# Halves and quarters for the last ten adjacency tiles of a two-layer graph network on eight cores

**Profiler page.** How to read it: one execution, slowest core, us unless ns; L and a number is a source line. 1 busy time by engine, 2 the same in 40 slices (tenths; PEclk the granted TensorE clock), 3 DMA queues, 4 the chain that set the end, 5 groups by cost and what they waited for, 6 DMA issues and landing times. The chain is left out here.

```text
span 833.8 us, 14175 instructions; the slowest of 8 cores (827.8 to 833.8 us)
## 1 busy us (share of the span) xinstructions
PE 656.1 (79%) x5440; PEld 546.4 (66%) x5440; DVE 569.9 (68%) x1367; ACT 209.7 (25%) x455; POOL 25.8 (3%) x31
## 2 busy tenths in 40 slices
PE   4997757657679788897978968877887879878896
PEld 3886545545558677776766757765666768657685
DVE  6865548677776768677586676757556577767766
ACT  5682108667530201101020010201101020112222
POOL 0000000000000000000000000000000000200000
PEclk9999998989999999999999999999999999999999
DMA  8999999999999999999999999999999999999993
GB/s 269 338 339 342 329 340 346 340 335 334 341 317 322 336 339 340 338 331 338 338 336 333 327 334 337 332 340 337 332 328 340 333 339 329 339 332 329 342 342 125
DMA packets 38495, 273.86 MB, mean 328 GB/s; under 512 B 4273, under 2 KB 4658, under 8 KB 5554
## 3 DMA queue, kind: packets, MB, share of 16 engines
q1 hardware_dynamic: 38450, 273.30, 97.5%
HBM read 272.76 MB, written 0.52 MB: 328 GB/s over the span
## 5 line engine op out<-in xcount | busy, mean ns | idle before, releaser
L1010 PE MATMUL agg_ps<-h,eq 128*128 128x258 f16 x4032 | 505.0, 280 | 152.8 <-PEq L346 128.9
L1010 PEld LDWEIGHTS agg_ps<-h,eq 128*128 128x128 f16 x4032 | 391.0, 100 | 254.1 <-issue 164.5
L730 DVE TENSOR_SCALAR eq<-adj_in 128x2048 f16<-128x2048 int32 (+1 forms) x259 | 315.0, 1217 | 221.9 <-DMA adj_in<-in_adj 216.6
L1053 PE MATMUL strip_ps<-y,prob 128*128 (+1 forms) x1024 | 127.0, 277 | 4.3 <-issue 2.2
L1053 PEld LDWEIGHTS strip_ps<-y,prob 128*128 128x128 f32 x1024 | 119.4, 192 | 7.8 <-issue 4.5
L468 ACT ACTIVATE agg_raw<-agg_ps 128x258 f32<-128x258 f32 x63 | 23.7, 386 | 366.4 <-PE agg_ps L1010 364.9
L860 DVE SCALAR_TENSOR_TENSOR prob<-r_row,g_col,mask 128x1024 f32<-128x1024 f32 (+3 forms) x67 | 82.7, 1236 | 3.0 <-ACT g_col L539 0.8
L457 ACT ACTIVATE gt<-adj_in,cst 128x2048 uint8<-128x2048 int32 x32 | 63.5, 1998 | 47.8 <-DMA adj_in<-in_adj 47.7
L413 POOL TENSOR_TENSOR head<-head,a_and_b 128x512 f32<-128x512 f32 x16 | 20.2, 1262 | 686.5 <-DVE head L759 627.1
L759 DVE SCALAR_TENSOR_TENSOR head<-agg_raw,scale_deg,head 128x128 f32<-128x128 f32 x126 | 36.8, 347 | 1.5
L486 ACT ACTIVATE log_var<-mean_var,cst 128x4 f32<-128x4 f32 (+2 forms) x21 | 6.2, 297 | 119.4 <-DVE mean_var L768 119.4
(11 more groups left out here) (120 smaller groups left out, 227.4 us busy)
## 6 DMA issues: line engine op xcount, KB each, us to landing
adj_in<-in_adj SPq DMA_DIRECT2D x254, 1024.0 KB, 9.5
head<-in_x SPq DMA_DIRECT2D x3, 1024.0 KB, 17.3
adj_in<-in_adj SPq DMA_DIRECT2D x3, 512.0 KB, 8.9
head<-in_x SPq DMA_DIRECT2D x1, 640.0 KB, 4.9
head<-in_x SPq DMA_DIRECT2D x1, 512.0 KB, 6.8
adj_in<-in_adj SPq DMA_DIRECT2D x2, 256.0 KB, 8.2
out_rows<-adj_in SPq DMA_DIRECT2D x2, 192.0 KB, 2.0
out_rows<-adj_in SPq DMA_DIRECT2D x1, 128.0 KB, 1.8
```

Of the source, the lines that this page charges most:

```text
L730: nc.vector.tensor_scalar(eq[:, g % EQ_RING, part], adj_in[:, g % ADJ_RING, part], 1.0, None, ALU.is_equal).then_inc(eq_made if g < CHUNKS ...
L1010: mm = nc.tensor.matmul(agg_ps[:, bank, 0:HW], rows, h[:, j, 0:HW], start=first, stop=last)
L1053: mm = nc.tensor.matmul(strip_out(i), prob[:, n % PROB_RING, i * P:(i + 1) * P], y[:, rows, :], start=(n == 0 and i % PER_BANK == 0), stop ...
```

**Starting point.**

- median of 3 runs: 837.44 us (834.84 to 837.64)
- the profiled execution's own time: 835.57 us
- its span on the slowest core (core 1): 833.8 us
- spans of the 8 cores: 827.8 to 833.8 us
- granted TensorE clock, mean of each core: 0.966 to 0.980
- busy: PE, PEld, DVE, ACT: 79%, 66%, 68%, 25%
- DMA, mean over the span: 328 GB/s, 273.86 MB

**Reference program.**

```python
h = relu(layernorm(x))                       # x: 8192 x 128, adj: 8192 x 8192 int32, symmetric
a = (adj == 1)
x = x + (a @ h / sum(a, axis=1)) @ W0.T + b0
h = relu(layernorm(x))
wh = h @ W1
e = leaky_relu(wh @ a1 + (wh @ a2).T, 0.2)
e = where(adj > 0, e, -9e15)
x = x + elu(softmax(e, axis=-1) @ wh)
```

**Change tried.** The last ten tiles (steps 246 to 255) are now all loaded in pieces: 246 to 254 as two halves, 255 as a half and two quarters. Each piece is stored in device memory as one contiguous block, its 128 rows one behind the other. The first half of a tile waits for the landing of all of the tile two before it, the second half for that of the first half of the tile before: each half waits for the half three places ahead. The second half of 255 is two quarters: the first waits for the first half of 254, the other for the second half of 254. VectorE still compares steps 246 to 253 with one instruction each, which waits for both halves.

```diff
--- before.py
+++ after.py
@@ -33,6 +33,15 @@
 X_CUTS = [2, 4, 8, 12]
 LEAK = 0.2
 LN_EPS = 1e-5
+SMALL_LOADS = 10
+
+
+def load_cuts(g, steps, tile):
+
+    if g == steps - 1:
+        return [0, tile // 2, tile // 4 * 3, tile]
+    return [0, tile // 2, tile] if g >= steps - SMALL_LOADS else [0, tile]
+
 LIFT = 36.0
 HW_TOP = 16384.0
 TINY = 1e-30
@@ -51,7 +60,8 @@
     TJ = (x.shape[0] // (P * D) - 2) // BLOCKS
     STEPS = adj.shape[0]
     TILE = adj.shape[2]
-    CUTS = {STEPS - 2: [0, TILE // 2, TILE], STEPS - 1: [0, TILE // 2, TILE // 4 * 3, TILE]}
+    CUTS = {g: load_cuts(g, STEPS, TILE) for g in (STEPS - 2, STEPS - 1)}
+    HALVED = range(STEPS - SMALL_LOADS, STEPS - 2)
     LATE_PIECES = [(g, i) for g in CUTS for i in range(1, len(CUTS[g]) - 1)]
     BLK = TJ * P
     CHUNKS = BLOCKS
@@ -261,6 +271,7 @@
         x_loaded = [sem(f"x_loaded{q}") for q in range(len(X_PARTS))]
         adj_loaded = [sem(f"adj_loaded{r}") for r in range(ADJ_RING)]
         piece_loaded = {(g, i): sem(f"piece{i}_of_step{g}_loaded") for g, i in LATE_PIECES}
+        half_loaded = {g: sem(f"second_half_of_step{g}_loaded") for g in HALVED}
         out_stored = sem("out_stored")
         fills_made = sem("fills_made")
         ident_made = sem("ident_made")
@@ -333,6 +344,8 @@
         def adj_wait(engine, g):
 
             engine.wait_ge(adj_loaded[g % ADJ_RING], 16 * (g // ADJ_RING + 1))
+            if g in HALVED:
+                engine.wait_ge(half_loaded[g], 16)
 
         def own_steps_upto(g):
             return len([s for s in OWN_STEPS if s <= g])
@@ -377,13 +390,26 @@
                 if g >= ADJ_RING:
                     sp.wait_ge(eq_made, g - ADJ_RING + 1)
                     limit = min([n for n in LIMIT_FROM if g >= LIMIT_FROM[n]], default=ADJ_RING)
+                    if g >= HALVED[0]:
+                        limit = 2
                     if limit < ADJ_RING:
                         adj_wait(sp, g - limit)
                     if own_steps_upto(g - ADJ_RING):
                         sp.wait_ge(gt_made, own_steps_upto(g - ADJ_RING))
-                for i, (lo, hi) in enumerate(zip(cuts_of(g), cuts_of(g)[1:])):
-                    loaded = adj_loaded[g % ADJ_RING] if i == 0 else piece_loaded[g, i]
-                    sp.dma_start(adj_in[:, g % ADJ_RING, lo:hi], adj[g][:, lo:hi]).then_inc(loaded, 16)
+                if g < HALVED[0]:
+                    sp.dma_start(adj_in[:, g % ADJ_RING, :], adj[g]).then_inc(adj_loaded[g % ADJ_RING], 16)
+                    continue
+                cuts = load_cuts(g, STEPS, TILE)
+                for i, (lo, hi) in enumerate(zip(cuts, cuts[1:])):
+                    loaded = adj_loaded[g % ADJ_RING]
+                    if i == 1:
+                        sp.wait_ge(adj_loaded[(g - 1) % ADJ_RING], 16 * ((g - 1) // ADJ_RING + 1))
+                    if i == 2:
+                        sp.wait_ge(piece_loaded[g - 1, 1], 16)
+                    if i >= 1:
+                        loaded = half_loaded[g] if g in HALVED else piece_loaded[g, i]
+                    piece = adj[g].rearrange("p f -> (p f)")[lo * P:hi * P].rearrange("(p f) -> p f", p=P)
+                    sp.dma_start(adj_in[:, g % ADJ_RING, lo:hi], piece).then_inc(loaded, 16)
             for b in range(STRIP_BANKS):
                 lo, hi = strip_tiles(b)
                 sp.wait_ge(out_made, b + 1)
@@ -1194,8 +1220,12 @@
             ordered[b] = np.concatenate(parts)
         parts = np.split(rows[order].transpose(1, 0, 2, 3), X_CUTS, axis=1)
         parts[0] = np.concatenate([weights, parts[0].reshape(P, -1)], axis=1)
-        in_maps.append({"in_x": np.concatenate([part.reshape(-1) for part in parts]),
-                        "in_adj": ordered.reshape(BLOCKS * BLOCKS, P, tj * blk), **shared})
+        steps = ordered.reshape(BLOCKS * BLOCKS, P, tj * blk)
+        for g in range(len(steps) - SMALL_LOADS, len(steps)):
+            cuts = load_cuts(g, len(steps), tj * blk)
+            pieces = [steps[g][:, lo:hi].reshape(-1) for lo, hi in zip(cuts, cuts[1:])]
+            steps[g] = np.concatenate(pieces).reshape(P, tj * blk)
+        in_maps.append({"in_x": np.concatenate([part.reshape(-1) for part in parts]), "in_adj": steps, **shared})
 
     nc = bacc.Bacc("TRN2", target_bir_lowering=False, num_devices=1, dynamic_dma_scratch_size=2048)
     arrays = {k: in_maps[0][k] for k in ("in_x", "in_adj", "in_rows")}
```

**Estimate beforehand.** The stream of adjacency tiles was taken to bound the kernel. Gains of up to 1.1 and 1.0 us, at most 2.1 together, were counted at about half: 837.4 - 1.0 = 836.4 us, range 833.2 to 840.0.

**Effect.** The kernel now needs 0.66% more time.

| | before | after |
|---|---|---|
| median, 6 runs each | 835.79 us (834.84 to 837.64) | 841.29 us (840.67 to 843.69) |
| ratio | | 1.0066, 95% interval 1.0054 to 1.0078 |
| spans of the 8 cores in the profiled execution | 827.8 to 833.8 us | 833.2 to 839.6 us |

The change makes the kernel slower by 5.5 us. The predicted time was 836.4 us, range 833.2 to 840.0; the measured one lies above it.

What follows compares the result with a forecast made beforehand.

Steps and rivals of the forecast that it cites:

- What bounds the kernel: Where the change acts, the stream of adjacency tiles was said to bound the kernel, engines busy 0.99 to 1.02 up to 815 us.
- Two halves, 3.1 us of transfer, still cover the gap between a landing and the next start: Last ten tiles: with 1.5 MiB in flight, about 4.6 us from issue to landing, the stream was expected to keep its rate.
- The 2.0 us landing of a small store: A small store lands within 2.0 us of its issue; set beside the 3.1 us of transfer in two halves.
- 9.0 us from issue to landing with 3 MiB in flight: Tile stream before the change: 9.0 us, read as the time 3.15 MB takes at 340 GB/s.
- The gain at the end: Last tile's three comparisons: only the last quarter's, about 0.43 us, would follow the last landing, saving up to 1.1 us.
- The other hoped-for term: Stream from 810 to 820 us: 301 and 312 GB/s; at 340 the same bytes would take 1.0 us less.
- The strongest rival: Eight more tiles at 301 GB/s: 27.9 instead of 24.7 us, about 840.6 us; no own chance, slower over 0.5% had 0.10.
- the sum: End-of-stream gains of up to 1.1 and 1.0 us, together at most 2.1 us, about half counted on.

**Why the prediction was wrong.**

The main cause: the added waits leave too little in flight. With 1.5 MiB in flight instead of 3, the mean rate over the 8 cores of the stream of adjacency tiles, which bounds the kernel, was 250 to 279 GB/s between 784 and 808 us, where it had been 336 to 342, and the last comparison ended 5.8 us later in the profiled execution. With the pieces kept and only the waits taken out, the kernel took 836.43 us beside 836.01 before (ratio 1.0005, 0.9986 to 1.0025); the change had 1.0066 (841.29 beside 835.79 us).

- **What bounds the kernel** was right: DMA. After the change the DMA engines stood idle for 17% of the time between 785 and 815 us (core 2), the last comparison ended 5.8 us later, and from there to the end of the span both kernels take 12.5 us.
- **"Two halves, 3.1 us of transfer, still cover the gap between a landing and the next start"** is the step that failed: each half waits for the one three places ahead, so two are left when one has landed. The prediction took 340 GB/s as given and worked out 4.6 us from issue to landing for 1.57 MB; measured were 5.7 us, and 1.57 MB in 5.7 us is 276 GB/s, which is about what the stream ran at. The transfer is not what a landing waits for alone. At the landing of step 244 (the last tile whose landing was told before the first of the halves was issued) about 0.14 MB of the next tile's 1.05 were left: most engines were almost a tile ahead of the one that came last. And the pieces issued at 788.81 us brought their first bytes at 790.8, at least 2.0 us later. A gap of 2 us was thus to be covered by what the engines that were ahead still had, which was next to nothing. By the Trainium skill, in "DMA: Bandwidth & Descriptors", section "Why a DMA increments its semaphore by 16 and not by 1", only the full count of 16 means that all data landed, and by its section "Two DMAs through the same engine are not ordered" nothing orders DMAs across the 16 engines. The trace agrees: in the changed kernel with one wait less at step 246, about three of the 16 engines (a share of 0.18) worked alone for 0.8 us before a landing was told, at 73 GB/s.
- **The 2.0 us landing of a small store**, which the prediction took for the size of the gap, was poor evidence for it. That store was issued after the stream had ended, so its landing shows nothing of how far engines drift apart in a long stream.
- **9.0 us from issue to landing with 3 MiB in flight** was read as transfer time at 340 GB/s and nothing else. That a full pipeline's time is bytes over rate says only that it was full. It does not tell how few bytes would keep it full. With 2 MiB the ratio was already 1.0037 as four halves and 1.0043 as two whole tiles.
- **The gain at the end**, at most 1.1 us by the prediction, was not there to be won. The prediction read three comparisons back to back, 1.54 us, as pieces that had landed together. But in the kernel before data still moved until 820.50 us, 0.75 us after the block had begun, and the last quarter's comparison started at 820.87; after the change it started at 826.62, with the last bytes at 826.25. That is 0.37 us behind the last bytes in both. The other hoped-for term, 1.0 us from the sagging rate between 810 and 820 us, was too large: 0.4 us of it is the end of the stream, as the kernel before ran at 342 GB/s from 815 to 819 us and only then ran out of work. It did not come either: with the pieces and without the waits, the stretch from 810 to 820 us still had 302 GB/s, beside 306 before.
- **The strongest rival**, that 4 KB packets and less in flight hold the stream at 301 GB/s, was priced close to what came (840.6 us, measured 841.29). Part of that is luck: it put 3.2 us on a median of 837.4, and what came was 5.5 us on 835.79, with the stream at 250 to 279 GB/s. Its 301 GB/s came from a stretch with 3 MiB in flight and its engines always busy, so it said nothing of what less in flight costs. Of its two causes the packets fell: contiguous halves in 4 KB packets cost nothing with 3 MiB in flight (ratio 1.0005), and whole tiles in 8 KB packets lose as much as the halves at 2 MiB (1.0043 and 1.0037). Less in flight was the one that counted, and slower by over 0.5% had a chance of 0.10.
- **The order in memory**, each piece stored as one contiguous block, has no term in the sum. It matters: with the tiles stored as before and all the waits kept, the kernel took 848.21 us (ratio 1.0139). The contiguous blocks thus saved about 0.7% of what the halves would have cost. Without the waits, halves out of stored tiles had 1.0047, on another chip.
- **What stays open** is how the loss divides between the switch from 3 to 1.5 MiB and the halves after it. By the rates over the 8 cores some 2 us of transfer are missing from 784 to 792 us (8 x 92 / 342) and 2.7 more from 792 to 808 (16 x 57 / 336). With the second half of step 246, the first tile in halves, no longer waiting for the whole tile ahead of it, nothing changed (1.0070, 1.0046 to 1.0093), but the queue still ran dry there. Why halves out of stored tiles are dearer with the waits, 59 us of engine time a MB against 50 (mean of 8 cores), was not tested either, and whether they are so without the waits is not shown.

**What to carry to other kernels.**

Bandwidth times the landing time of a lone transfer (340 GB/s times 2.0 us, 0.7 MB) was no measure of how much must be in flight here: 1.5 and 2 MiB were too little, 3 MiB were enough. It must also cover how far the slowest DMA engine is behind the others. Before a window of loads is made tighter, look in short slices at how much still moves when a landing releases the next issue; if most engines are already idle there, the window is at its limit. When a tile is cut into pieces, store the pieces contiguously, and test the cut and the tighter waits apart: here the cut was free and the waits cost 5.5 us. And before a gain is counted on, look at when the last bytes move, and not only at which instructions stand back to back.

**What the runs showed of the hardware.**

- Pieces of 512 KB in 4 KB packets ran at 328 to 331 GB/s from 780 to 810 us with 3 MiB in flight, the tiles of 1 MiB before at 339 and 342 on the core shown from 780 to 800. By the Trainium skill, in "DMA: Bandwidth & Descriptors", section "Bandwidth", DMAs should be batched to 1 MiB or more for 75% of peak, a rule that it draws from transfers issued from GpSimd. That did not bind here: with enough of them in flight, halves took the same time (1.0005).
- By the Trainium skill, in "DMA: Bandwidth & Descriptors", section "Latency and other measured facts", the first byte comes some 0.6 us after the issue on the path of SyncE. Inside this stream the traces had about 1 us (issue 805.54, rate back at 806.5) and at least 2.0 us (788.81 to 790.8); the measurement decides.
- Halves read as 4 KB runs out of 8 KB rows cost 59 us of engine time a MB with three halves in flight (56 to 65 on single cores), contiguous ones 50 (48 to 52).
- Of two chips one ran the same kernel before at 836.01 and the other at 847.78 us, 1.4% apart, twice the effect studied here.
